# The state of a GRU over 16 graphs: its fp16 halves transposed by DMA instead of by TensorE, ScalarE and VectorE

### What is the reference?

```python
A = (adj != 0).astype(x.dtype)
h = x                                    # 128 nodes x 128 features per graph
for l in range(5):
    m = jnp.einsum('bnd,de->bne', h, weight[l])
    agg = jnp.einsum('bij,bid->bjd', A, m)
    h = _gru_cell(agg, h, w_ih, w_hh, b_ih, b_hh)
return h * mask[..., None]
...
h = jnp.maximum(_layernorm(x, axis=-1), 0.0)
x = x + _L0_gnn_ref(h, adj, ...)         # row-normalised adj, one product, relu
h = jnp.maximum(_layernorm(x, axis=-1), 0.0)
x = x + _L1_gnn_ref(h, adj, ...)         # the GRU above
h = jnp.maximum(_layernorm(x, axis=-1), 0.0)
x = x + _L2_gnn_ref(h, adj, ...)         # scaled Laplacian, softplus
h = jnp.maximum(_layernorm(x, axis=-1), 0.0)
x = x + _L3_gnn_ref(h, adj, ...)         # aggregation, two dense layers
```

### Which lines change?

From a group's second layer on, two DMA transposes, issued by SP, write `node_hi` from `state_hi` and `node_lo` from `state_lo`, and the aggregation waits for both. The PE transposes into `ps_T`, ACT's copy to `node_hi` and DVE's subtraction to `node_lo` remain for the first layer of each group alone, so 16 of each are gone. `STEP_GROUP` is as before, but the lists of all engines are new: DVE, for instance, now has `aggregate_low(12)`, `(13)` and `(14)` closer together. The banks of the products and the numbers and places of the filler products are new too.

```diff
+        hi_turned, lo_turned = ([*sems(" ".join(f"{n}{g}" for g in range(NG)))] for n in ("hi_turned", "lo_turned"))
...
+            def turn_high(k):
+                g = STEP_GROUP[k]
+                sp.wait_ge(state_hi_done, k + 1)
+                sp.dma_start_transpose(graphs(node_hi[g][:]), state_hi[g][:]).then_inc(hi_turned[g], 16)
+
+            def turn_low(k):
+                g = STEP_GROUP[k]
+                sp.wait_ge(state_ready, k + 1)
+                sp.dma_start_transpose(graphs(node_lo[g][:]), state_lo[g][:]).then_inc(lo_turned[g], 16)
...
+            turn_high(2); turn_low(2); turn_high(4); turn_low(4); turn_high(5); turn_low(5); turn_high(7); turn_low(7)
+            turn_high(8); turn_low(8); turn_low(9); turn_high(9); turn_high(10); turn_low(10); turn_high(11); turn_low(11)
+            turn_high(12); turn_low(12); turn_low(13); turn_high(13); turn_high(14); turn_low(14); turn_high(15)
+            turn_low(15); turn_high(16); turn_low(16); turn_high(17); turn_low(17); turn_high(18); turn_low(18)
+            turn_high(19); turn_low(19)
...
-            def node_low(k):
-                g = STEP_GROUP[k]
-                dve.wait_ge(node_hi_done, k + 1)
-                nc.vector.tensor_tensor(node_lo[g][:], across(rows, GROUPS[g]) if STEP_LAYER[k] == 0 else psT[:], node_hi[g][:],
-                                        ALU.subtract).then_inc(node_ready, 1)
+            def node_low(g):
+                dve.wait_ge(node_hi_done, g + 1)
...
+            late_weights(); update(7); take_new(8); update(8); reset(9); aggregate_low(10); candidate(9); take_new(9)
+            update(9); reset(10); candidate(10); aggregate_low(11); take_new(10); update(10); aggregate_low(12); reset(11)
+            candidate(11); take_new(11); aggregate_low(13); reset(12); update(11); candidate(12); aggregate_low(14)
...
-            def node_high(k):
-                g = STEP_GROUP[k]
-                if STEP_LAYER[k] == 0:
-                    act.wait_ge(norm1.rows_ready, g + 1)
-                    nc.scalar.activation(node_hi[g][:], across(rows, GROUPS[g]), ACT.Copy).then_inc(node_hi_done, 1)
-                else:
-                    act.wait_ge(turned, k + 1)
-                    nc.scalar.activation(node_hi[g][:], psT[:], ACT.Copy).then_inc(node_hi_done, 1)
+            def node_high(g):
+                act.wait_ge(norm1.rows_ready, g + 1)
+                nc.scalar.activation(node_hi[g][:], across(rows, GROUPS[g]), ACT.Copy).then_inc(node_hi_done, 1)
 
             def state_high(k):
                 g = STEP_GROUP[k]
                 if STEP_LAYER[k] == 0:
-                    act.wait_ge(turned, k + 1)
+                    act.wait_ge(turned, g + 1)
                     nc.scalar.activation(state[g][:], psT[:], ACT.Copy)
                     nc.scalar.activation(state_hi[g][:], psT[:], ACT.Copy).then_inc(state_hi_done, 1)
...
+            gate_n(7); aggregate_high(9); gate_n(8); gate_z(8); gate_r(9); state_high(11); aggregate_high(10); gate_z(9)
+            state_high(12); gate_n(9); gate_r(10); gate_z(10); state_high(13); aggregate_high(11); gate_n(10); gate_r(11)
+            aggregate_high(12); state_high(14); gate_z(11); gate_n(11); aggregate_high(13); gate_r(12); gate_z(12)
+            state_high(15); aggregate_high(14); gate_r(13); gate_n(12); gate_z(13); gate_n(13); gate_r(14); state_high(16)
...
-            def warm(times):
-
+            def warm(name, times):
+
+                ps = bank[name]
+                if ps.name in held:
+                    pe.wait_ge(*held.pop(ps.name))
                 for _ in range(times):
-                    nc.tensor.matmul(psH[:, 0:P], filler[:], filler[:], start=True, stop=True)
-
-            def warm_late(times):
-                pe.wait_ge(agg_split, STEPS)
-                for _ in range(times):
-                    nc.tensor.matmul(psQ[:, 0:P], filler[:], filler[:], start=True, stop=True)
+                    nc.tensor.matmul(ps[:, 0:P], filler[:], filler[:], start=True, stop=True)
 
             def fold(l):
...
-            def transposes(k):
+            def transposes(g):
+                pe.wait_ge(norm1.rows_ready, g + 1)
+                take(psT, state_hi_done, FIRST_STEP[g] + 1)
+                turn(psT, rows, GROUPS[g]).then_inc(turned, 1)
+
+            def aggregate(k):
                 g = STEP_GROUP[k]
                 if STEP_LAYER[k] == 0:
-                    pe.wait_ge(norm1.rows_ready, g + 1)
-                    take(psT, state_hi_done, k + 1)
-                    turn(psT, rows, GROUPS[g]).then_inc(turned, 1)
+                    pe.wait_ge(node_ready, g + 1)
+                    pe.wait_ge(pattern_done, g + 1)
                 else:
-                    pe.wait_ge(state_new, PREVIOUS[k] + 1)
-                    take(psT, node_ready, k + 1)
-                    turn(psT, state[g], GROUPS[0]).then_inc(turned, 1)
-
-            def aggregate(k):
-                g = STEP_GROUP[k]
-                pe.wait_ge(node_ready, k + 1)
-                if STEP_LAYER[k] == 0:
-                    pe.wait_ge(pattern_done, g + 1)
+                    pe.wait_ge(hi_turned[g], 16 * STEP_LAYER[k])
+                    pe.wait_ge(lo_turned[g], 16 * STEP_LAYER[k])
                 take(psQ, agg_split, k + 1)
...
+            warm("T", 148); l0_turn(0); warm("Q", 12); l0_products(0); fold(0); fold(1); l0_owns(0); l0_sum(0)
+            warm("Z", 32); l0_turn(1); fold(2); fold(3); fold(4); l0_products(1); l0_turn(2); l0_owns(1); warm("Q", 9)
+            l0_sum(1); l0_products(2); warm("J", 10); transposes(0); l0_owns(2); warm("Z", 18); row_of_extremes()
...
+            l0_sum(3); warm("I", 7); state_r(1); state_z(1); message_r(1); message_z(1); state_h(1); message_n(1)
+            transposes(2); state_h(2); warm("I", 19); aggregate(2); state_z(2); state_r(2); message_r(2); aggregate(3)
+            message_z(2); message_n(2); state_r(3); state_z(3); message_z(3); message_r(3); state_h(3); aggregate(4)
...
+            message_z(10); message_n(10); aggregate(11); state_r(11); state_h(11); state_z(11); message_r(11); aggregate(12)
...
+            state_r(17); state_z(17); message_r(17); state_h(17); message_z(17); message_n(17); aggregate(18); state_h(18)
+            state_r(18); state_z(18); message_r(18); out_turn(1); l2_turn(0); message_z(18); l2_products(0); message_n(18)
+            l2_sum(0); lap_turn(2); aggregate(19); warm("I", 11); lap_turn(3); state_r(19); state_z(19); out_turn(2)
+            message_r(19); state_h(19); l2_turn(1); message_z(19); message_n(19); warm("Q", 8); l2_products(1)
+            warm("X", 12); l2_sum(1); warm("I", 15); out_turn(3); mix(0); warm("Q", 28); hide0(0); l2_turn(2); hide1(0)
+            l2_products(2); l2_turn(3); l2_sum(2); project(0); l2_products(3); mix(1); l2_turn(4); l2_sum(3); l2_products(4)
+            hide0(1); hide1(1); l2_sum(4); mix(2); project(1); mix(3); hide0(2); hide1(2); hide1(3); mix(4); hide0(3)
+            project(2); hide0(4); hide1(4); project(3); project(4)
```

More of the change, by code:

```diff
@@ L44 @@
 LAST_PIECE = [max(p for p, group in enumerate(PIECE_GROUP) if group == g) for g in range(NG)]
[L47 to L60, removed]
+BANK_OF = dict(l0_turn="R J X Z".split(),
+               l0_products="I I R J".split(),
+               l0_owns="I H H X".split(),
+               l0_sum="T X I T".split(),
+               message_n="X J X I X T J T I I J I T X J T X I X T".split(),
+               out_turn="X J X H".split(),
+               lap_turn="X I H J".split(),
+               l2_turn="T I J X T".split(),
+               l2_products="R R T H X".split(),
+               l2_sum="J R H J Z".split(),
+               mix="X R R J T".split(),
+               hide0="R H R H I".split(),
+               hide1="I J Z I Z".split(),
+               project="Z I R J I".split())
 FOLD_PACK = dict(ihT=GATES * P, msgT=LAYERS * P)
@@ L304, in add_b2 @@
                                         b2.to_broadcast([P, len(part), P]), ALU.add).then_inc(b2_added, 1)
[L306 to L314, removed]
+            identity(); root0(0); root0(1); add_bias(0); root0(2); root0(3); root1(0); add_bias(1); add_bias(2); root1(1)
+            state_low(0); add_bias(3); root1(2); state_low(1); keep(0); state_low(2); keep(1); state_low(3); state_low(4)
+            keep(2); root1(3); state_low(5); keep(3); state_low(6); keep(4); state_low(7); keep(5); state_low(8); keep(6)
+            state_low(9); root_of_sums(0); state_low(10); root_of_sums(1); keep(7); keep(8); state_low(11); keep(9)
+            state_low(12); root_of_sums(2); state_low(13); keep(10); root_of_sums(3); state_low(14); keep(11); add_loops(0)
+            add_loops(1); state_low(15); keep(12); keep(13); scale_adj(0); state_low(16); scale_adj(1); keep(14)
+            state_low(17); keep(15); add_loops(2); state_low(18); keep(16); root2(0); keep(17); scale_adj(2); state_low(19)
```

(101 more changed lines are left out.)

55 lines of the change are left out of this document (2 added, 53 removed).

### Where does the old version spend its time?

How to read it: one execution, slowest core, us unless ns; L and a number is a source line. 1 busy time by engine, 2 the same in 40 slices (tenths; PEclk the granted TensorE clock), 3 DMA queues, 4 the chain that set the end, 5 groups by cost and what they waited for, 6 DMA issues and landing times.

```text
span 183.8 us, 3732 instructions; the slowest of 8 cores (180.4 to 184.1 us)
## 1 busy us (share of the span) xinstructions
PE 170.0 (92%) x1290; PEld 116.8 (64%) x1290; DVE 155.0 (84%) x450; ACT 136.6 (74%) x250; POOL 95.5 (52%) x103
## 2 busy tenths in 40 slices
PE   7929989997899999799999989999989989999994
PEld 7917779864445655355565546554458689987793
DVE  0346999999999999987996999999999999993942
ACT  2034789797988989396877967768769979898850
POOL 1202546419285384749993758745727273535510
PEclk9999999999999999999999999999999999999999
DMA  4999200000000000000000000000000000001022
GB/s 74 171 300 346 101 4 0 2 4 0 0 0 0 5 0 0 0 4 0 2 0 4 0 0 2 4 0 0 2 4 0 0 5 0 0 4 57 0 101 70
DMA packets 3185, 5.81 MB, mean 32 GB/s; under 512 B 480, under 2 KB 992, under 8 KB 3168
## 3 DMA queue, kind: packets, MB, share of 16 engines
q1 hardware_dynamic: 3168, 5.59, 10.9%
HBM read 4.54 MB, written 1.05 MB: 30 GB/s over the span
## 4 chain that ended last, share of the span: by engine, by line
DVE 38%; PE 36%; ACT 10%; DMA 7%; issue 6%; SPq 1%; DVEq 0%
DMA x<-x_in 7%; DVE norm_stats L320 4%; DVE rgate L441 3%; PE ps_T L762 3%; DVE node_lo L429 3%; PE ps_I L964 2%; DVE agg_lo L435 2%; DVE own L365 2%; PE ps_R L828 2%; PE ps_R L827 2%; PE ps_R L826 2%; DVE state L460 2%; PE ps_Z L826 2%; DVE norm_mv L326 2%; PE ps_Z L827 2%
## 5 line engine op out<-in xcount | busy, mean ns | idle before, releaser
L275 POOL TENSOR_TENSOR state_lo<-state,state_hi 128x512 f16<-128x512 f32 x20 | 23.6, 1184 | 32.9 <-ACT state_hi L662 21.7
L249 POOL TENSOR_TENSOR norm_rstd<-norm_var,minus_half 128x4 f32<-128x4 f32 (+1 forms) x18 | 17.0, 945 | 28.0 <-DVE norm_var L332 25.5
L280 POOL TENSOR_TENSOR kept<-zgate,state 128x512 f32<-128x512 f32 x20 | 25.3, 1269 | 11.4 <-ACT zgate L677 11.3
L608 ACT ACTIVATE rows<-x,norm_shift,norm_rstd 128x128 f32<-128x128 f32 x48 | 19.8, 483 | 9.5 <-POOL norm_shift L252 9.5
L320 DVE BATCH_NORM_STATS2 norm_stats<-x 128x6 f32<-128x128 f32 x64 | 14.0, 278 | 8.0 <-DMA x<-x_in 7.8
L671 ACT ACTIVATE rgate<-ps_R,brz,gscale 128x512 f32<-128x512 f32 x20 | 15.5, 776 | 6.6 <-PE ps_R L828 6.6
L677 ACT ACTIVATE zgate<-ps_Z,brz,gscale 128x512 f32<-128x512 f32 x20 | 15.5, 777 | 2.6 <-PE ps_Z L828 2.4
L666 ACT ACTIVATE agg_hi<-ps_Q 128x512 f16<-128x512 f32 x20 | 11.9, 596 | 6.0 <-PE ps_Q L850 5.9
L441 DVE SCALAR_TENSOR_TENSOR rgate<-ps_H,bhn,rgate 128x512 f32<-128x512 f32 x20 | 14.9, 745 | 1.6 <-ACT rgate L671 1.4
L435 DVE TENSOR_TENSOR agg_lo<-ps_Q,agg_hi 128x512 f16<-128x512 f32 x20 | 13.7, 684 | 1.0 <-ACT agg_hi L666 0.5
L773 PE MATMUL ps_H<-filler 128*128 128x128 f16 x196 | 13.5, 234 | 1.1 <-DVE filler L336 1.1
(11 more groups left out here) (273 smaller groups left out, 513.4 us busy)
## 6 DMA issues: line engine op xcount, KB each, us to landing
x<-x_in SPq DMA_DIRECT2D x4, 256.0 KB, 9.5
adjT<-adjT_in SPq DMA_DIRECT2D x4, 256.0 KB, 9.5
adj<-adj_in SPq DMA_DIRECT2D x4, 256.0 KB, 9.5
out<-hid SPq DMA_DIRECT2D x3, 256.0 KB, 2.5
fold_pack<-fold_in SPq DMA_DIRECT2D x1, 512.0 KB, 10.5
late_pack<-late_in SPq DMA_DIRECT2D x1, 448.0 KB, 10.1
out<-hid SPq DMA_DIRECT2D x2, 128.0 KB, 1.9
l_pack<-l_in SPq DMA_DIRECT2D x1, 192.0 KB, 8.5
```

The lines of the kernel that those rows point to most:

```text
L249: nc.gpsimd.tensor_tensor(at(n.rstd, part), at(n.var, part), at(minus_half, part), ALU.pow)\
L275: nc.gpsimd.tensor_tensor(state_lo[g][:], state[g][:], state_hi[g][:], ALU.subtract).then_inc(state_ready, 1)
L280: nc.gpsimd.tensor_tensor(kept[g][:], zgate[g][:], state[g][:], ALU.mult).then_inc(kept_done, 1)
L608: last = nc.scalar.activation(of(rows, b), of(x, b), ACT.Relu, bias=n.shift[:, b:b + 1], scale=n.rstd[:, b:b + 1])
```

### What were the times without the change?

| | |
|---|---|
| time, median of 2 runs | 186.02 us (185.44 to 186.6) |
| the profiled execution's own time | 185.86 us |
| its span on the slowest core | 184.1 us (cores: 180.4 to 184.1) |
| PE busy, share of the span | 170.0 us, 92% |
| DVE busy | 155.0 us, 84% |
| ACT busy | 136.6 us, 74% |
| POOL busy | 95.5 us, 52% |
| granted TensorE clock | full in all 40 slices |
| chain that ended last | DVE 38%, PE 36%, ACT 10%, DMA 7% |

### Did it help?

Faster: a run takes 2.3% less time than it did.

The changed kernel takes 181.78 us (median of 11 runs, 179.96 to 183.27) where the kernel before takes 185.5 us (median of 10). The ratio is 0.9772, with a 95% interval of 0.973 to 0.9815: it is faster by 2.3%, 4.2 us of 185.5. The interval leaves no doubt that it is faster; that it is so by more than 2% is likely, not certain. Medians here are over all executions, ratios and what is worked out from them only over those without the disturbance in which the cores of one die run some per cent longer at a lower granted clock, so that 3.7 us between the medians stand beside 4.2 us by the ratio.

What follows compares the result with a forecast made beforehand. TensorE and VectorE were taken to bound the GRU in turn, with TensorE's smaller saving capping the gain: 7.0 us less 1.5 us for the longer way gives 5.5 us, so 186.0 - 5.5 = 180.5 us, range 175 to 192 us.

Steps and rivals of the forecast that it cites:

- TensorE saves 7.0 us and, with the smaller saving, sets the gain: GRU loop: 16 transposes of a group, 0.44 us each, leave PE, which stays full; at most about 7 us gained.
- VectorE and TensorE take turns as the limit: GRU: PE busy 20.00 us from 80 to 100 us, DVE 19.83 of 20 us from 120 to 140 us.
- VectorE's 10.9 us: GRU loop: 16 subtractions of 0.684 us each are removed from DVE, 10.9 us in all.
- ScalarE's saving counts for little: GRU loop: 16 copies of 0.597 us, 9.6 us, leave ACT; work taken off it alone would not count for much.
- A transpose takes twice a plain store, 3.8 us, and the way gets 4 us longer, to 5.6 us: From new state to aggregation: 5.6 us instead of 1.7 us, with a transpose at twice a 1.9 us store.
- With three or four groups interleaved the extra way fits in, and 1.5 us cover the start and the end: A group's steps come 16 to 20 us apart, hiding 4 us; group 0's start and group 3's end cost 1.5 us.
- The new lists were taken as part of the change, with no term of their own: Instruction orders of all engines: the forecast's sum gave them no size.
- The way to the other side: DMA queue: 3.5 us a transpose, 7 us a pair against 5.5 us a step, about 200 us; slower by over 2%: 0.24.

### Why was the prediction right, and where its sizes were off?

The forecast was 180.5 us, faster; 181.78 us was measured. The main cause of the gain is the one forecast: TensorE, which is full in the middle of the GRU, no longer makes 16 groups of four transposes. Of the 20 steps (a step is one layer of one group) the eight in the middle, with 3.5 us of these transposes, shrank by 3.9 us of the 4.9 us between the two traced executions, and with nothing but the transposes put back, as extra instructions ahead of the aggregations, the kernel took 185.48 us, 0.1% from the kernel before: 4.0 us of the gain of 4.2 us were gone. (They stand behind the wait for both halves there and lengthen the way too, so that TensorE's time alone may be worth less.) The longer way through the DMA was hidden but for 3.0 us of TensorE's waits. That the sum came within 1.3 us is partly luck, for several of its sizes were off.

- *TensorE saves 7.0 us and, with the smaller saving, sets the gain.* The durations were right and the limit too, in the middle. But putting the 7.0 us back cost only 4.0 us, and where TensorE isn't the limit they bought nothing: steps 16 to 19, where VectorE is full, took 28.6 us after 28.4.
- *VectorE and TensorE take turns as the limit; VectorE's 10.9 us got no term.* VectorE is a limit, as said: one more subtraction a step, 16.1 us in all, cost 12.7 us (193.59 us). But its busy time fell by only 6.3 us, as other instructions came to lie beside GpSimd's and lasted longer: 16 normalisations take 6.1 us instead of 3.5 us. What the removed subtractions were worth is not shown. Nor is it by the run with the work of all three engines put back, 196.72 us: VectorE is busy for 9.1 us more there than in the kernel before.
- *ScalarE's saving counts for little.* It held roughly: 9.9 us put back cost 2.7 us (184.02 us).
- *A transpose takes twice a plain store, 3.8 us, and the way gets 4 us longer, to 5.6 us.* Oversized: it lands in 2.4 to 2.5 us, and undisturbed the way from a new state to its low half's landing is 4.4 us, 2.7 us more than the 1.7 us before. Over the 16 steps it is up to 6.9 us, where a half is made late or the queue is taken.
- *With three or four groups interleaved the extra way fits in, and 1.5 us cover the start and the end.* It did fit in, but only just. TensorE waited 3.0 us ahead of four of the 16 later aggregations, 1.8 us more than in the kernel before: at group 0's second and group 3's last step, as forecast, but also at two steps in between, where the forecast had nothing. The room was judged too large. Of the 16 to 20 us between two steps of a group, only the 5.3 to 7.9 us between a new state and its aggregation are room for the way, and the new lists leave 0.1 to 2.7 us of them after the landing. One more issue of 1.27 us ahead of each low half cost 9.5 us (191.78 us), and TensorE's waits ahead of the aggregations rose to 13.4 us.
- *The new lists were taken as part of the change, with no term of their own.* They are what lets the DMA in: with the old lists and the DMA transposes the kernel took 207.04 us, 11.6% slower than before, with 23.7 us of waits of TensorE ahead of the aggregations and a granted clock of 0.83 in one stretch of 20 us. The old lists leave the aggregations where the short way had them, and ScalarE's rounds the state late, 2.0 us after the update on average and 11.3 us at most, against 0.4 us on average in the changed kernel. The Trainium skill, DMA: Bandwidth & Descriptors, section Rules for kernel authors, advises to issue a DMA early, compute, and wait late, so that its fixed cost overlaps; these two runs agree, 207.04 us with the old order and 181.78 us with lists that were made anew.
- *The way to the other side, a queue too slow at 3.5 us a transpose and about 200 us.* It did not happen, since SP is held only 1.2 us by one, 2.4 us a step. It is near, though: with every transpose issued twice, 5.0 us a step, the kernel took at least 208.87 us.

In the forecast's sum, 7.0 - 1.5 = 5.5 us, the first term was 3.0 us too large by the run with the transposes put back, and the second stands beside 1.8 us more of waits. The two corrected terms alone would give 4.0 - 1.8 = 2.2 us, less than the 4.2 us found, so the relief of VectorE and ScalarE, to which the sum gave nothing, or the new order of the lists must have made up for it. How much each did stays open, and so does what the best lists for the old way would give: the one attempt, with the old pieces put into the new lists by a fixed rule, took 203.83 us and waited for just those pieces.

### What carries over to other kernels?

When work moves from a busy engine to a DMA, the room for the longer way is the time between the producer and the consumer in the engines' lists, and not the distance between two turns of the same group; here it was 5.3 to 7.9 us in the kernel before, and the way took 4.4 us or more. A way that fits with 0.1 us to spare costs next to nothing, and one more issue of 1.3 us in it a step cost 9.5 us. The lists have to be made for it, with the halves made at once and their consumer later; without that the same change cost 11.6%.

Work that was removed can be put back where nobody waits for it, to see what its removal was worth. Its busy time has to be read from that run and not taken from the kernel before: the subtraction put back took 16.1 us instead of 10.9 us, so its 12.7 us are not the worth of what was removed.

### What did the runs show of the hardware?

- One 128x512 fp16 transpose from on-chip memory to on-chip memory lands 2.4 to 2.5 us after its issue begins in most cases, and 4.1 us at most in the changed kernel; it holds the issuing queue mostly for 1.17 to 1.27 us, where the first plain loads of the kernel held it for 0.38 to 0.43 us. The 32 transposes make 17,408 packets more (20,576 instead of 3,168), all under 512 B, and bring the queue's share of the 16 engines from 10.9% to 23.5%.
- A subtraction on VectorE that reads two tiles of on-chip memory and begins while a GpSimd instruction runs can last until that one has ended: six of 16 took 1.2 to 1.8 us instead of 0.68 us. A GpSimd instruction that begins just behind one is held as well (`kept` took 1.75 us instead of 1.26). The subtractions of the same size that read a bank of products took 0.66 to 0.69 us, with GpSimd busy beside 13 of 16.
- TensorE stood for 4.3 us with the old lists, the granted clock fell meanwhile to the 1.2 GHz level and stayed there until nearly 109 us, 4.8 us after the wait (0.43 us between products instead of 0.22), so that a wait in a full loop cost more than its length.
